# Another order of the same steps on four engines of a transformer block

## The edit

The steps are the same and do the same products; their order changes in the lists of TensorE, VectorE, ScalarE and GpSimd, with banks and waits to suit. Some steps change engine: magnitudes(1) goes from VectorE to ScalarE, more of the low parts of the hidden values go from VectorE to GpSimd, all four squares of sequence 1 are done by ScalarE (one before) and three of sequence 0 by GpSimd, y_out goes to VectorE for every sequence. The throwaway products that bridge waits (keep_warm) after the first 19 go from 14 to 9. Score and weighing steps stand next to each other more often: counting changes between score steps, steps that weigh or turn maxima, and all others along TensorE's list, there are 62 before and 51 after, and 14 returns from scores directly to full steps instead of 16.

TensorE, in the middle of the list:

```diff
-            scores_by_query(3, 0, 0, 6).then_inc(scores_by_query_done, 1)
-            gate_up(1, 0, 4).then_inc(gate_up_done, 1)
-            scores_by_query(3, 1, 0, 2).then_inc(scores_by_query_done, 1)
-            gate_up(1, 1, 6).then_inc(gate_up_done, 1)
-            scores_by_query(3, 2, 0, 4).then_inc(scores_by_query_done, 1)
-            gate_up(1, 2, 2).then_inc(gate_up_done, 1)
-            scores_by_query(3, 3, 0, 6).then_inc(scores_by_query_done, 1)
-            square_sums(0, 4).then_inc(square_sums_done, 1)
-            gate_up(1, 3, 2).then_inc(gate_up_done, 1)
...
+            scores_by_query(3, 1, 2, 6).then_inc(scores_by_query_done, 1)
+            scores_by_query(3, 2, 0, 4).then_inc(scores_by_query_done, 1)
+            gate_up(1, 0, 2).then_inc(gate_up_done, 1)
+            scores_by_key(2, 0, 0, 6).then_inc(scores_by_key_done, 1)
...
+            scores_by_key(2, 2, 0, 6).then_inc(scores_by_key_done, 1)
+            scores_by_query(3, 3, 2, 4).then_inc(scores_by_query_done, 1)
+            gate_up(1, 1, 0).then_inc(gate_up_done, 1)
+            gate_up(1, 2, 2).then_inc(gate_up_done, 1)
+            gate_up(1, 3, 4).then_inc(gate_up_done, 1)
+            scores_by_key(2, 3, 0, 2).then_inc(scores_by_key_done, 1)
+            weigh_values(2, 0, 6).then_inc(weigh_values_done, 1)
+            turn_max(3, 7).then_inc(turn_max_done, 1)
+            square_sums(0, 4).then_inc(square_sums_done, 1)
+            scores_by_key(3, 0, 0, 6).then_inc(scores_by_key_done, 1)
```

TensorE, the scores and weighings of sequences 0 and 1:

```diff
-            scores_by_query(1, 1, 2, 6).then_inc(scores_by_query_done, 1)
-            scores_by_key(0, 0, 0, 4).then_inc(scores_by_key_done, 1)
-            scores_by_key(0, 1, 2, 6).then_inc(scores_by_key_done, 1)
-            scores_by_key(0, 2, 0, 4).then_inc(scores_by_key_done, 1)
-            scores_by_key(0, 3, 2, 6).then_inc(scores_by_key_done, 1)
-            weigh_values(0, 0, 0).then_inc(weigh_values_done, 1)
-            scores_by_query(1, 2, 2, 4).then_inc(scores_by_query_done, 1)
-            scores_by_query(1, 3, 0, 6).then_inc(scores_by_query_done, 1)
+            scores_by_query(1, 0, 4, 6).then_inc(scores_by_query_done, 1)
+            scores_by_key(0, 0, 0, 2).then_inc(scores_by_key_done, 1)
+            scores_by_query(1, 1, 4, 6).then_inc(scores_by_query_done, 1)
+            scores_by_query(1, 2, 0, 2).then_inc(scores_by_query_done, 1)
+            scores_by_query(1, 3, 4, 6).then_inc(scores_by_query_done, 1)
+            scores_by_key(0, 1, 0, 2).then_inc(scores_by_key_done, 1)
+            scores_by_key(0, 2, 4, 6).then_inc(scores_by_key_done, 1)
+            scores_by_key(0, 3, 0, 2).then_inc(scores_by_key_done, 1)
+            weigh_values(0, 0, 4).then_inc(weigh_values_done, 1)
```

VectorE, up to the last maxima of sequence 1 (before, then after):

```diff
-            maxima(1, 1, 1, 6).then_inc(maxima_done, 1)
-            magnitudes(2).then_inc(magnitudes_done, 1)
-            scaled(nc.vector, 0).then_inc(scaled_done, 1)
-            group_scale(1).then_inc(group_scale_done, 1)
-            signed(0).then_inc(signed_done, 1)
-            above_half(1).then_inc(above_half_done, 1)
-            maxima(1, 2, 0, 2).then_inc(maxima_done, 1)
...
+            group_scale(1).then_inc(group_scale_done, 1)
...
+            above_half(1).then_inc(above_half_done, 1)
...
+            maxima(1, 3, 1, 6).then_inc(maxima_done, 1)
+            scaled(nc.vector, 0).then_inc(scaled_done, 1)
+            split_maxima(1).then_inc(split_maxima_done, 1)
+            signed(0).then_inc(signed_done, 1)
+            scaled(nc.vector, 1).then_inc(scaled_done, 1)
```

ScalarE, ahead of the heads of sequence 1 (all new there), and between the exponentials of sequence 3:

```diff
+            weights_bf16(1).then_inc(weights_bf16_done, 1)
+            weights_bf16(2).then_inc(weights_bf16_done, 1)
+            magnitudes(1).then_inc(magnitudes_act, 1)
+            weight_signs(1).then_inc(weight_signs_done, 1)
             heads_out(1, 0, 0).then_inc(heads_out_done, 1)
...
+            squares(1, 1).then_inc(squares_act, 1)
             exps(3, 2, 0, 2).then_inc(exps_done, 1)
             exps(3, 2, 1, 6).then_inc(exps_done, 1)
+            squares(1, 2).then_inc(squares_act, 1)
+            squares(1, 3).then_inc(squares_act, 1)
             hidden_high(1, 3).then_inc(hidden_high_done, 1)
             exps(3, 3, 0, 2).then_inc(exps_done, 1)
```

More of the change, by code:

```diff
@@ L391, in _ @@
             halve_squares(0).then_inc(halve_squares_done, 1)
[L392 to L403, removed]
+            pool.wait_ge(hidden_high_done, 5)
+            hidden_low(nc.gpsimd, 1, 0).then_inc(hidden_low_pool, 1)
             pool.wait_ge(exps_done, 18)
@@ L421, in _ @@
             causal(3, 1).then_inc(causal_done, 1)
+            pool.wait_ge(squares_act, 3)
+            add_squares(1, 1).then_inc(add_squares_done, 1)
+            pool.wait_ge(exps_done, 30)
+            causal(3, 2).then_inc(causal_done, 1)
+            pool.wait_ge(squares_act, 4)
+            pool.wait_ge(add_squares_done, 4)
+            add_squares(1, 2).then_inc(add_squares_done, 1)
+            pool.wait_ge(exps_done, 32)
+            causal(3, 3).then_inc(causal_done, 1)
+            pool.wait_ge(squares_act, 5)
+            pool.wait_ge(add_squares_done, 5)
+            add_squares(1, 3).then_inc(add_squares_done, 1)
+            pool.wait_ge(add_squares_done, 6)
+            halve_squares(1).then_inc(halve_squares_done, 1)
+            pool.wait_ge(moments2_done, 3)
+            inverse_deviation2(2).then_inc(inverse_deviation2_done, 1)
             pool.wait_ge(mean_squares_done, 2)
             inverse_rms(1).then_inc(inverse_rms_done, 1)
[L424 to L431, removed]
             pool.wait_ge(moments2_done, 4)
@@ L636, in _ @@
[L636 to L639, removed]
+            act.wait_ge(scores_by_key_done, 2)
+            exps(0, 1, 0, 0).then_inc(exps_done, 1)
+            exps(0, 1, 1, 2).then_inc(exps_done, 1)
+            act.wait_ge(scores_by_key_done, 3)
+            exps(0, 2, 0, 4).then_inc(exps_done, 1)
+            exps(0, 2, 1, 6).then_inc(exps_done, 1)
+            act.wait_ge(scores_by_key_done, 4)
@@ L657, in _ @@
             exps(1, 3, 1, 6).then_inc(exps_done, 1)
+            act.wait_ge(turn_weights_done, 2)
+            weights_out(1, 3).then_inc(weights_out_act, 1)
+            act.wait_ge(turn_weights_done, 3)
+            weights_out(2, 2).then_inc(weights_out_act, 1)
+            act.wait_ge(turn_weights_done, 4)
+            weights_out(3, 3).then_inc(weights_out_act, 1)
+            act.wait_ge(turn_weights_done, 6)
+            weights_out(5, 2).then_inc(weights_out_act, 1)
+            act.wait_ge(turn_x_done, 3)
@@ L690, in _ @@
[L690 to L694 removed]
+            silus(0, 1, 4).then_inc(silus_done, 1)
             act.wait_ge(inverse_deviation2_done, 2)
@@ L697, in _ @@
             normalized2(1).then_inc(normalized2_done, 1)
+            modulated1(3, 0).then_inc(modulated1_act, 1)
+            act.wait_ge(turn_x1_done, 2)
+            modulated2(1, 1).then_inc(modulated2_act, 1)
+            act.wait_ge(project_qk_done, 7)
+            heads_out(3, 0, 0).then_inc(heads_out_done, 1)
+            act.wait_ge(gate_up_done, 3)
+            act.wait_ge(hidden_done, 1)
+            silus(0, 2, 2).then_inc(silus_done, 1)
+            act.wait_ge(project_qk_done, 8)
@@ L725, in _ @@
+            shift_out(2, 4).then_inc(shift_out_act, 1)
+            squares(0, 3).then_inc(squares_act, 1)
+            act.wait_ge(turn_weights_done, 11)
+            weights_out(10, 5).then_inc(weights_out_act, 1)
+            act.wait_ge(project_v_done, 4)
+            values_out(3, 0).then_inc(values_out_act, 1)
+            act.wait_ge(gate_up_done, 5)
+            silus(1, 0, 2).then_inc(silus_done, 1)
             act.wait_ge(scores_by_key_done, 9)
             exps(2, 0, 0, 0).then_inc(exps_done, 1)
-            exps(2, 0, 1, 4).then_inc(exps_done, 1)
+            act.wait_ge(hidden_done, 5)
@@ L754, in _ @@
-            exps(3, 2, 0, 0).then_inc(exps_done, 1)
-            exps(3, 2, 1, 4).then_inc(exps_done, 1)
+            exps(2, 2, 1, 6).then_inc(exps_done, 1)
+            act.wait_ge(gate_up_done, 6)
+            silus(1, 1, 0).then_inc(silus_done, 1)
+            act.wait_ge(gate_up_done, 7)
+            silus(1, 2, 2).then_inc(silus_done, 1)
+            act.wait_ge(hidden_done, 6)
+            hidden_high(1, 1).then_inc(hidden_high_done, 1)
+            act.wait_ge(hidden_done, 7)
+            hidden_high(1, 2).then_inc(hidden_high_done, 1)
@@ new lines, in _ @@
+            act.wait_ge(gate_up_done, 8)
+            silus(1, 3, 4).then_inc(silus_done, 1)
+            act.wait_ge(scores_by_key_done, 12)
+            exps(2, 3, 0, 0).then_inc(exps_done, 1)
+            act.wait_ge(turn_max_done, 4)
+            shift_out(3, 7).then_inc(shift_out_act, 1)
+            exps(2, 3, 1, 2).then_inc(exps_done, 1)
+            act.wait_ge(square_sums_done, 1)
+            squares(1, 0).then_inc(squares_act, 1)
+            act.wait_ge(scores_by_key_done, 13)
+            exps(3, 0, 0, 0).then_inc(exps_done, 1)
@@ new lines, in _ @@
```

(185 more changed lines are left out.)

818 lines of the change are left out of this document (308 added, 510 removed).

## What the kernel has to compute

```python
mod = (silu(c) @ wmod).reshape(4, 6, 1, -1)      # shifts, scales, gates
h = layernorm(x) * (1 + ca) + sa                 # x: 4 sequences x 256 x 256
x = x + ga * attention(h)                        # 16 heads of 16, causal softmax, proj and bias
h = layernorm(x) * (1 + cb) + sb
x = x + gb * ffn(h)      # ternary weights by groups of 64: silu(gate) * up, rms_norm, down
```

## Baseline

| | value |
|---|---|
| time, median of 3 (lowest to highest) | 174.34 us (172.71 to 175.33) |
| time of the profiled execution, and its span | 173.01 us, 171.0 us |
| TensorE busy, products | 156.2 us, 91%, 1989 instructions |
| VectorE busy | 127.5 us, 75%, 214 instructions |
| ScalarE busy | 106.4 us, 62%, 163 instructions |
| GpSimd busy | 82.1 us, 48%, 89 instructions |
| granted TensorE clock, mean | 0.995 of full |
| chain that ended last: TensorE, VectorE, ScalarE | 77%, 15%, 3% |
| gate and up products | 256 of 286 ns, 33.7 us |
| row maxima on VectorE | 32 of 950 ns, 29.2 us |
| exponentials on ScalarE | 32 of 811 ns, 23.9 us |
| causal masks on GpSimd | 12 of 1327 ns, 15.9 us |
| low parts of the hidden values (VectorE) | 13 of 834 ns, 10.7 us |
| sums of squares on GpSimd | 11 of 1295 ns, 14.2 us |
| high parts of the hidden values (ScalarE) | 16 of 627 ns, 9.8 us |

### One profiled run, no edit

One profiled execution on the slowest core, in us unless ns is written; L12 is line 12 of the kernel. 1 busy time (PEld: TensorE's weight loads), 2 busy tenths in 40 slices (PEclk: granted clock), 3 DMA queues, 4 the chain that ended last, 5 costly groups with the idle time before them and its releaser, 6 DMA issues.

```text
span 171.0 us, 4594 instructions
## 1 busy us (share of the span) xinstructions
PE 156.2 (91%) x1989; PEld 132.6 (78%) x1993; DVE 127.5 (75%) x214; ACT 106.4 (62%) x163; POOL 82.1 (48%) x89
## 2 busy tenths in 40 slices
PE   7969999979768768999999999999999999999991
PEld 2648877777645557879998899998786989999891
DVE  1154999999999999899988868853367637758753
ACT  3229998998812679944368931298974372885340
POOL 5236005932990364970059180478987203364421
PEclk9999999999999999999999999999999999999997
DMA  5999930015000000000000000000010001000101
GB/s 133 370 352 384 379 125 4 0 36 217 6 4 0 0 4 0 0 4 4 0 0 4 0 2 4 0 4 0 4 65 2 4 0 61 0 4 0 61 0 61
DMA packets 7115, 9.82 MB, mean 57 GB/s; under 512 B 820, under 2 KB 5812, under 8 KB 6968
## 3 DMA queue, kind: packets, MB, share of 16 engines
q1 hardware_dynamic: 6392, 9.18, 15.6%
q10 hardware_dynamic: 704, 0.36, 0.7%
HBM read 8.49 MB, written 1.06 MB: 56 GB/s over the span
## 4 chain that ended last, share of the span: by engine, by line
PE 77%; DVE 15%; ACT 3%; issue 2%; DVEq 0%
PE PS L1448 16%; PE PS L1347 8%; PE PS L1457 7%; PE PS L1418 6%; PE PS L1288 5%; PE PS L1365 5%; PE PS L1392 4%; PE PS L1438 4%; DVE nparts L887 4%; PE PS L1331 4%; PE PS L1355 3%; DVE wmask L969 3%; PE PS L1426 2%; PE PS L1373 2%; PE PS L1467 2%
## 5 line engine op out<-in xcount | busy, mean ns | idle before, releaser
L1448 PE MATMUL PS<-h2p,wguT 128*128 128x256 f32 x256 | 33.7, 286 | 0.0
L1448 PEld LDWEIGHTS PS<-h2p,wguT 128*128 128x128 f32 x256 | 31.5, 191 | 0.6 <-DVE h2p L925 0.3
L887 DVE TENSOR_REDUCE nparts<-PS 128x6 f32<-128x768 f32 x32 | 29.2, 950 | 2.0 <-PE PS L1373 1.8
L519 ACT ACTIVATE probs<-PS 128x768 f32<-128x768 f32 x32 | 23.9, 811 | 7.6 <-PE PS L1401 6.7
L302 POOL TENSOR_SCALAR_AFFINE_SELECT probs<-probs 128x1024 f32<-128x1024 f32 x12 | 15.9, 1327 | 13.0 <-ACT probs L519 13.0
L535 ACT ACTIVATE sg<-PS 128x512 f32<-128x512 f32 x16 | 9.5, 591 | 17.6 <-PE PS L1448 17.6
L323 POOL TENSOR_TENSOR hsq<-hsq 128x512 f32<-128x512 f32 x11 | 14.2, 1295 | 7.1 <-ACT hsq L545 6.9
L929 DVE TENSOR_TENSOR hb<-sg,PS 128x512 f32<-128x512 f32 x16 | 10.9, 684 | 6.9 <-ACT sg L535 6.6
L1347 PE MATMUL PS<-hT,wqk 128*128 128x256 f32 x64 | 14.7, 381 | 0.0
L1288 PE MATMUL PS<-warm 128*128 128x512 bf16 x29 | 9.7, 462 | 5.2 <-ACT hT L488 2.5
L1418 PE MATMUL PS<-probs,vz 128*32 128x256 f32 (+1 forms) x256 | 12.0, 328 | 1.9 <-DVE nparts L887 1.8
(11 more groups left out here) (121 smaller groups left out, 337.7 us busy)
## 6 DMA issues: line engine op xcount, KB each, us to landing
wraw<-in_w_gate_up SPq DMA_DIRECT2D x2, 1024.0 KB, 10.5
xs<-in_x SPq DMA_DIRECT2D x4, 256.0 KB, 7.6
wmod_sb<-in_wmod SPq DMA_DIRECT2D x1, 1024.0 KB, 11.7
wraw<-in_w_down SPq DMA_DIRECT2D x1, 1024.0 KB, 13.1
gate<-gates SPq DMA_DIRECT2D x1, 1024.0 KB, 4.5
out_x<-ob SPq DMA_DIRECT2D x8, 128.0 KB, 1.7
wmod_sb<-in_wmod SPq DMA_DIRECT2D x1, 512.0 KB, 4.2
wqk<-in_w_attn SPq DMA_DIRECT2D x1, 512.0 KB, 7.0
```

What stands on the lines that cost most here:

```text
L519: return nc.scalar.activation(probs[:, u, 2 * h:2 * h + 2, :], two_banks(at)[:, :, 0:HW], ACT.Exp, scale=SCALE)
L887: return nc.vector.tensor_reduce(nparts[b % 2][:, u, 2 * h:2 * h + 2, :], two_banks(at)[:, :, 0:HW].rearrange("p a (k n) -> p a k n", n=P) ...
L1448: last = mm(bank(at + g)[:, i * T:(i + 1) * T], wguT[:, n % CT, col:col + P], h2p[:, n // CT, n % CT, :], start=(n == 0), stop=(n == 2 * C ...
```

## Timing with the edit

Run time went up by 0.53%.

The changed kernel takes 174.26 us (median of 20; 172.7 to 175.9) against 173.43 us of the kernel before (median of 20, same chips; 171.93 to 175.33): ratio 1.0053, 95% interval 1.003 to 1.0076. That is half a per cent slower. 170.8 us was forecast; the range, 166.5 to 176.5, holds the time, the direction was wrong. A ratio compares only the runs in the chip's usual, fast state, so it can differ a little from the quotient of the medians.

The account below looks back on a forecast made before the run. VectorE was taken to bound 20 to about 70 us, TensorE the rest. 174.3 - 3.3 - 1.0 + 0.8 was given as 169.2, raised to 170.8 us for possible losses to ScalarE; range 166.5 to 176.5.

Parts of the forecast that it names:

- VectorE bounds the first stage, TensorE the rest: Whole kernel: VectorE sets the time from 20 to about 70 us, TensorE is full from 70 us on.
- The last maxima of sequence 1: VectorE's first stage: 4.4 us of work leaves the stretch ahead of them, so they end near 43.4, not 47.75 us.
- 3.3 us of it were to reach the end: Of the 4.4 us taken from VectorE ahead of sequence 1's last maxima, 3.3 us shorten the kernel.
- 0.09 us for each of eleven changes fewer: TensorE's order: changes between score, weighing or maxima, and full steps fall from 62 to 51, saving 1.0 us.
- 0.8 us of waiting at turn_max(3) and between the exponentials: TensorE waits 0.8 us: four short sums cover the shift's copy, and ScalarE puts three squares between exponentials.
- ScalarE's four weight passes: Ahead of the heads of sequence 1: the first stage can lose some gain to ScalarE, so 170.8 instead of 169.2 us.
- The strongest way to the other side: Twelve scores by key, sequences 1 to 3, wait 0.5 us each for exponentials: 6 us, kernel 177 us; chance of slower 0.20.

## Looking back

### Why the prediction was wrong

The main cause: a small copy, cast or two-input operation of VectorE that started beside a GpSimd operation ended only when GpSimd's did. split_maxima(2) is a chain of four such operations, which TensorE's turn_max(2) waits for. The new order runs four GpSimd operations of 1.26 to 1.30 us beside it, and it takes 3.99 us instead of 0.69, so that TensorE stands empty for 2.42 us; the two subtractions that follow on VectorE (the low parts of h2 and of the hidden values) take 0.90 and 1.75 us instead of 0.68. One added wait that lets VectorE do the split and both subtractions first brings 174.26 us to 170.39.

Point by point:

- VectorE bounds the first stage, TensorE the rest: right for the old order. In the new one VectorE sets TensorE's pace until gate_up(1, 0) at 102 us: when throwaway products kept TensorE's clock up through the hole, its 1.2 us came back as 1.04 us of waiting for VectorE's maxima and the time stayed at 173.92 us.
- The last maxima of sequence 1 were to end at 43.4 instead of 47.75 us: 44.51 us, 3.2 us earlier instead of 4.4. The chain that ended last goes through ScalarE between 22 and 39 us, over its four weight passes of 1.8 to 1.9 us ahead of the heads of sequence 1. That was named as a risk, and it is the likely reason; no run tested it.
- 3.3 us of it were to reach the end: this is the step that failed. Up to 90 us TensorE is busy 82.47 us instead of 79.10, so 3.4 us are won. Once GpSimd waits for the split and both subtractions they do reach the end (170.39 us, ratio 0.9768 to the kernel before, and 11.5 us of TensorE not busy instead of 14.8). In the changed kernel they are lost again between 92 and 102 us, where TensorE needs 9.84 us for a stretch that takes 5.84 with that wait. The sum priced each VectorE operation by its length in the old order, and that length holds only beside the GpSimd work of the old order.
- 0.09 us for each of eleven changes fewer between 32-row, 32-column and full products, 1.0 us in all: not seen. (The two lists, with throwaway products taken as full ones, have 61 such changes before and 51 after, so it is ten.) The gate-and-up products fell from 33.7 to 33.3 us of busy time, but those for the heads rose from 14.7 to 15.1 and those of the down step from 13.3 to 13.6. With GpSimd held for the split and both subtractions, at a mean clock of 0.999, TensorE's busy time is 156.6 us against 156.2 before. The steps left between scores still pay (2.14 against 1.92 us). The mere count was worth less than was put on it; no run measured it by itself.
- 0.8 us of waiting at turn_max(3) and between the exponentials: TensorE is empty for 0.50 us from 120 to 130 us, where it was 0.12. So 0.4 us came, and 0.26 us of it, right behind the four short sums, waits for VectorE's copy of the weighed values and not for the shift.
- The sum was added up wrongly: 174.3 - 3.3 - 1.0 + 0.8 is 170.8 and not 169.2. The forecast of 170.8 us was meant to hold 1.6 us for ScalarE's four weight passes, but its terms already give that number, so nothing was set aside for them. The 170.39 us of the kernel with the added wait lie close to the forecast partly by luck: the 1.0 us for fewer changes didn't come, and the waiting was 0.4 us instead of 0.8.
- The strongest way to the other side, score steps waiting for their exponentials for 6 us in all: it didn't come; from 110 to 140 us TensorE is empty for 0.5 us. The loss came from an engine that the prediction had left out: neither its sum nor its rivals have GpSimd.

In times the balance is this. The wait for the split alone took 174.26 us to 171.78, the wait for both subtractions too to 170.39: 2.5 and 1.4 us that the clash costs, 3.9 in all (the runs are from different chips). Without it the new order would have won 3.0 us on the 173.43 of the kernel before; with it the order lost 0.8. The half clock behind the hole, 3.18 us for eight products that take 1.95 at full clock, is no further term: with throwaway products in the hole it was gone, and the time was still 173.92 us.

Why the new order fell so badly: of sequence 0, GpSimd did the low parts 1 and 3 of the hidden values and two squares before, and does the low parts 0, 2 and 3 and three squares after, so its work comes in one piece from 87.72 to 95.68 us. In the old order it paused from 94.36 to 97.83 us, over the split. When that pause was filled with 3.8 us of repeated work, the old kernel lost 1.7 us (176.35 us, ratio 1.0097): two of the split's four operations took 1.25 and 1.23 us, and the subtraction that gate_up(1, 0) waits for took 1.75 us instead of 0.69.

### What to carry to other kernels

When an order is changed, lay VectorE's and GpSimd's timelines over each other: a VectorE operation of 0.18 us that feeds TensorE took 1.2 us there, and a chain of four took as long as four of GpSimd's. One wait on GpSimd, at the place where VectorE's chain is what TensorE waits for, gave 3.9 us here; the same kind of wait at another split gave nothing, since GpSimd's work then fell beside other two-input work of VectorE. Before paying for a better clock, look whether TensorE or the engine that feeds it sets the pace behind the hole.

### What the runs showed of the hardware

- VectorE beside GpSimd, in the changed kernel: a COPY of 128x16 elements took 1.30 us instead of 0.16, a CAST of 128x32 took 1.19 instead of 0.18, a TENSOR_TENSOR with both inputs in SBUF 1.20 instead of 0.19, each ending within 0.05 us of the GpSimd operation. With GpSimd held for the split alone, the two larger subtractions behind it took 1.59 and 1.75 us, and 0.68 each once it was held for them too. The Trainium skill, "SBUF — State Buffer", section "Who interferes with whom", says that VectorE and GpSimd share one pair of ports as an exclusive lock, that a VectorE operation with two SBUF inputs contends with a GpSimd one that reads SBUF, and that copies and casts can too; these rows agree.
- Maxima aren't touched: two of them take 1.81 us beside GpSimd work in the changed kernel (89.89 us on), and 1.81 us from 93.66 us in the kernel where GpSimd waits for the split and both subtractions and so stands still. The product of a PSUM and an SBUF input (hb) takes 0.69 us beside GpSimd's squares (88.69 us). The same section says that a reduction never contends, and that a VectorE operation with at most one SBUF input outside the two-port modes doesn't; the trace agrees.
- It goes both ways: in the kernel where GpSimd waits for the earlier split (sequence 1), GpSimd's sums of x and the projection's bias (xs) took 2.13 and 2.15 us beside VectorE's weight passes, and 1.27 us at 41.92 us, beside VectorE's maxima.
- After 2.42 us without a product the granted clock fell to 0.50 of full, the level of 1.2 GHz, from 96 to 98 us, while TensorE was busy all the time; eight products of project_v took 3.18 us instead of 1.95. A shorter hole had either outcome: after 1.65 us (GpSimd held for the split alone) the clock stayed at 1.00 and gate_up(1, 0) took 2.14 us; after 1.45 us in the old kernel with GpSimd's pause filled, where TensorE had been empty for 0.17 and 0.39 us shortly before, it was 0.50 from 102 to 104 us and the step took 3.46.
